# Copies that round weights and repeat keys shared between ScalarE and VectorE, with new PSUM banks and new orders, in a two-layer cross-attention on eight cores

## The chip, the cores and the metric

The kernel runs on the eight cores of one Trainium2 chip. Each core does half of the rows of one of four batches and exchanges nothing with the others. The metric is the device time in microseconds of the slowest core.

## What is computed

Two layers of cross-attention with the same context of 154 rows follow each other. The second has 16 heads of 64, a causal mask, an output projection, a residual and a layer norm.

```python
q = x @ Wq;  k = ctx @ Wk;  v = ctx @ Wv                  # layer 0, d = 256
y = softmax(q @ k.T * d ** -0.5) @ v + x
Qh, Kh, Vh = heads(y @ W_Q), heads(ctx @ W_K), heads(ctx @ W_V)      # layer 1
scores = Qh @ Kh.T / 8 + mask
out = y + merge(softmax(scores) @ Vh) @ W_O
return (out - mean(out)) * rsqrt(var(out) + 1e-5) * gamma + beta
```

x is (4, 1024, 256) and the context (4, 154, 256), both float32.

## The kernel before

A core has 512 rows (N) as four tiles of 128 (NT). The 154 keys are split into a main part of 128 and a tail of 26, padded to 32. To keep float32 precision at the faster rate, an operand of a matmul is split into two rounded parts, `hi` (a copy to fp32r) and `lo` (what is left); a product is three matmuls, hi·hi, hi·lo, lo·hi (`product`, L826). Small products on the first layer's path run in plain float32 (`whole`, L834).

Each engine runs a list of named steps, one table per engine in `ORDERS`; engines wait for each other by semaphores. Nothing else decides the order. The steps that the texts below speak of are:

- Layer 0: `keys0` (Wk times the context), `mix` (Wq times that), `scores0 t` for four tiles, `max0`, `exp0`, `inverse0`, `norm0` (softmax; `norm0` scales `probs0` in SBUF, L621), `values0_*`, `turn0 t` (transposes of probabilities, L894), `turn0_hi` / `turn0_lo` (the split of these, `pt0_main_hi` and `pt0_main_lo`), `y 0` and `y 1` (attention times values, two halves of 128 columns), `y_add` (plus x, L643), `y_hi`, `y_lo` (split of y).
- Layer 1, weights: `wq_hi c` and `wo_hi c` round a quarter of W_Q or W_O (128 x 512) from the buffer that the DMA filled; before, always on ScalarE (L407 through `split_wq`, `split_wo`). `wq_lo c`, `wo_lo c` take the rest on GpSimd (L376).
- Layer 1, heads in four groups g of four: `keys g`, `keys_hi g`, `keys_lo g`; `keys_twice g` repeats the rounded keys on the other 64 partitions (two copies of 64 x 308). `values h`, `values_tail`; `queries p` for eight pairs p of heads, `queries_hi`, `queries_lo`, `queries_twice`.
- 16 steps s = 4g + t: `scores s pair` (bank `scores0` or `scores1`), `max`, `exp` (L503), `inverse`, `norm s` (on GpSimd, L370), `turn s` (five transposes, L994 and L1000), `turned_out s` (copy to `pt_main`, ScalarE or VectorE), `tail_hi`, `tail_lo`, `attend_tail p`, `attend p`, `project p t` (into the sums of W_O), `keep t` (puts y into those sums, L922). The last group goes by halves. Then the layer norm on VectorE with three square roots on ScalarE.

A score matmul waits until the exponentials of the step before have emptied its bank, and an `exp s` waits for `norm s-3`, since `exps` is a ring of three. So maxima, exponentials and norms of three engines meter TensorE's list.

PSUM has eight banks of 128 x 512. For the early steps a table, `FIRST_BANKS`, says which bank each uses, and `free_bank` makes a step wait until the user before it is emptied. `warm` is a run of matmuls on zeros (WARM = 7) before the first data arrive. All loads are issued by SyncE in one queue, in the order of use (L320).

Counters of the copies are shared by all quarters, since one engine makes them in one order:

```python
def split_wq(c):
    pool.wait_ge(wq_hi, c + 1)
```

## Time and profile before

| what | us |
|---|---|
| median of 3 runs | 90.99 (90.96 to 91.28) |
| profiled execution | 91.18 |
| its span, slowest core (4) | 89.4 |
| spans of all cores | 88.3 to 89.4 |
| TensorE busy | 81.5 |
| TensorE weight loads | 65.5 |
| VectorE busy | 64.4 |
| ScalarE busy | 67.6 |
| GpSimd busy | 45.5 |

The time of a run holds some 1.8 us more than the span. Busy shares are averages over the whole span; in the profile by slices, the DMA queues are busy in the first quarter and at the very end, and TensorE's row shows 9 (90% or more) in nearly every slice from 12 us on. A busy TensorE is not one at its peak, since ends of matmuls are modelled; the distance from start to start is the better reading. PE is TensorE, DVE VectorE, ACT ScalarE, POOL GpSimd.

### The profile page before, as it was taken

What the parts mean: (1) busy time and instruction counts of PE and PEld (TensorE: products, weight loads), DVE (VectorE), ACT (ScalarE), POOL (GpSimd) and SP (SyncE); (2) the same over time, 40 slices, a digit from 0 to 9 for tenths busy, and PEclk for the clock granted to TensorE, in tenths of its full rate; (3) what the DMA queues carried; (4) which work ended last, traced back from release to release, by engine and by line L of the source; (5) the groups of instructions that cost most, each with busy time, mean ns of one, the idle gap of its engine ahead of it and who ended that gap; (6) DMA issues with size and microseconds to landing.
All of it is one profiled execution on the core that took longest, in us unless ns stands there. A gap on an engine that the chain in (4) does not pass through costs nothing.

```text
span 89.4 us, 1704 instructions; the slowest of 8 cores (88.3 to 89.4 us)
## 1 busy us (share of the span) xinstructions
PE 81.5 (91%) x538; PEld 65.5 (73%) x538; DVE 64.4 (72%) x151; ACT 67.6 (76%) x219; POOL 45.5 (51%) x65
## 2 busy tenths in 40 slices
...
DMA packets 2744, 6.63 MB, mean 74 GB/s; under 512 B 304, under 2 KB 944, under 8 KB 2736
## 3 DMA queue, kind: packets, MB, share of 16 engines
...
## 4 chain that ended last, share of the span: by engine, by line
PE 55%; DMA 11%; POOL 11%; DVE 10%; ACT 4%; issue 3%; SPq 3%
DMA wq_raw<-packed_dram 11%; PE job L826 11%; PE acc L826 8%; PE turned_main L994 7%; PE job L1028 7%; POOL probs L370 6%; PE scores L984 5%; PE scores L986 4%; SPq L320 3%; PE scores L826 2%; DVE yT L766 2%; DVE x_halves L751 2%; POOL wo_lo L376 2%; PE job L1005 2%; PE job L1007 2%
## 5 line engine op out<-in xcount | busy, mean ns | idle before, releaser
L370 POOL TENSOR_TENSOR probs<-exps,inv_sums 128x512 f32<-128x512 f32 (+1 forms) x32 | 21.6, 698 | 9.1 <-DVE inv_sums L697 8.8
L503 ACT ACTIVATE exps<-scores,neg_max 128x154 f32<-128x154 f32 x64 | 24.2, 391 | 1.7 <-DVE neg_max L691 1.2
L691 DVE TENSOR_REDUCE neg_max<-scores 128x2 f32<-128x308 f32 x32 | 15.0, 473 | 1.6 <-PE scores L986 0.5
L503 ACT ACTIVATION_READ_ACCUMULATOR exps<-scores,neg_max 128x1 f32 x64 | 13.2, 206 | 0.0
L994 PE MATMUL turned_main<-ident,probs 128*128 128x128 f32 x64 | 9.8, 276 | 0.8 <-ACT pt_main L407 0.5
L994 PEld LDWEIGHTS turned_main<-ident,probs 128*128 128x128 f32 x64 | 7.3, 140 | 2.4 <-issue 1.9
L392 POOL CAST cT_hi<-qT_hi 128x512 fp32r<-128x512 f32 (+1 forms) x4 | 2.3, 611 | 12.2 <-ACT qT_hi L407 12.2
L986 PE MATMUL scores<-keys_lo,qT_hi 128*128 128x308 f32 x24 | 8.3, 346 | 0.0
L376 POOL TENSOR_TENSOR wq_lo<-wq_raw,wq_hi 128x512 fp32r<-128x512 f32 x4 | 5.1, 1277 | 6.1 <-ACT wq_hi L407 6.1
L826 PE MATMUL acc<-wo_hi,cT_hi 128*128 128x256 f32 x24 | 7.0, 291 | 0.0
L407 ACT ACTIVATE pt_main<-turned_main 128x512 f32<-128x512 f32 x10 | 6.0, 600 | 1.3 <-PE turned_main L994 1.2
L603 DVE TENSOR_TENSOR cT_lo<-job,cT_hi 128x512 fp32r<-128x512 f32 (+1 forms) x10 | 5.7, 574 | 1.5 <-ACT cT_hi L407 1.5
L826 PE MATMUL acc<-wo_hi,cT_lo 128*128 128x256 f32 x24 | 6.7, 280 | 0.0
L826 PE MATMUL acc<-wo_lo,cT_hi 128*128 128x256 f32 x24 | 6.7, 280 | 0.0
L826 PE MATMUL job<-yT_hi,wq_hi 128*128 128x512 f32 x16 | 6.4, 403 | 0.1
L826 PE MATMUL job<-yT_hi,wq_lo 128*128 128x512 f32 x16 | 6.3, 394 | 0.0
L826 PE MATMUL job<-yT_lo,wq_hi 128*128 128x512 f32 x16 | 6.3, 391 | 0.0
L1028 PE MATMUL job<-pt_main,v_main 128*64 128x512 f32 x24 | 6.2, 613 | 0.0
L607 DVE COPY mix<-job 128x308 f32<-128x308 f32 x1 | 0.5, 479 | 7.5 <-PE job L834 7.5
L376 POOL TENSOR_TENSOR wo_lo<-wo_raw,wo_hi 128x512 fp32r<-128x512 f32 x4 | 5.1, 1281 | 0.9 <-ACT wo_hi L407 0.9
L407 ACT ACTIVATE cT_hi<-job 128x512 fp32r<-128x512 f32 (+1 forms) x10 | 5.1, 514 | 0.5 <-PE job L1028 0.5
L603 DVE TENSOR_TENSOR pt_tail<-turned_tail,pt_tail 64x512 fp32r<-64x512 f32 (+1 forms) x8 | 5.0, 622 | 0.4
...
## 6 DMA issues: line engine op xcount, KB each, us to landing
...
```

The costliest lines, as they stand in the source:

```text
L320: sp.dma_start(dst, rows).then_inc(into, 16)
L370: last = pool.tensor_tensor(dst, exps[:, s % RING, :, first:first + width], inv_sums[:, t, :].unsqueeze(2).broadcast_to([P, HG, width]), A ...
L376: return pool.tensor_tensor(dst, whole, hi.bitcast(F32), ALU.subtract)
L407: return act.activation(dst, src, ACT.Copy, scale=scale)
L503: last = act.activation(exps[:, s % RING, h, :], bank_of("scores", s, pair)[:, a * J:(a + 1) * J], ACT.Exp, bias=neg_max[:, t, h:h + 1], a ...
L603: return dve.tensor_tensor(dst, whole, hi.bitcast(F32), ALU.subtract)
L691: dve.tensor_reduce(neg_max[:, t, 2 * pair:2 * pair + 2], two, AX.X, ALU.max, negate=True)\
L826: last = pe.matmul(dst, a, b, start=start and k == 0 and m == 0, stop=stop and k == n - 1 and m == 2, skip_group_check=not (start and stop))
L984: pe.matmul(both[:, cols], stack(p)[:, a, rows], keys[0][:, p, cols], start=a == 0, stop=False, skip_group_check=True)
L986: pe.matmul(both, qT[0][:, p % 4, rows], keys[1][:, p, :], start=False, stop=True, skip_group_check=True).then_inc(scores_ready, 1)
L994: last = pe.transpose(bank_of("turn", s)[:, h * P:(h + 1) * P], probs[:, s % RING, h * JM:(h + 1) * JM], ident[:, :])
L1028: last = pe.matmul(rows[a * DK:(a + 1) * DK, :], v_main[:, (HG * g + h) * DK:(HG * g + h + 1) * DK], pt_main[:, g % 2, h, :], start=False, ...
```

## The change

Six of the eight copies that round weights move from ScalarE to VectorE (`wq_hi` 0, 1, 3 and `wo_hi` 0, 2, 3), and `keys_twice` 2 and 3 too. Since two engines now make them, each quarter has a semaphore of its own. `FIRST_BANKS` gives the early steps other banks. WARM goes from 7 to 8, and 2 and 3 matmuls of 64 columns on zeros follow `keys0` and `mix`. All four orders are new. Every copy still has 128 x 512 or 64 x 308 elements, and no matmul of the computation is added or dropped.

```diff
-WARM = 7
+WARM = 8
+FILL = {"keys0": 2, "mix": 3}
...
 FIRST_BANKS = {
-    ("warm",): "scores0", ("keys0",): "job0", ("mix",): "job1", ("values0_main",): "turned_main", ("values0_tail",): "turned_tail",
-    ("scores0", 0): "scores0", ("scores0", 1): "scores1", ("scores0", 2): "acc0", ("scores0", 3): "acc1",
-    ("turn0_main",): "scores0", ("turn0_tail",): "scores1", ("y", 0): "acc0", ("y", 1): "acc1",
-    ("keys", 0): "job0", ("keys", 1): "job1", ("keys", 2): "turned_main", ("keys", 3): "turned_tail",
-    ("values", 0): "turned_main", ("values", 1): "turned_tail", ("values_tail",): "turned_main",
+    ("keys0",): "job0", ("mix",): "job1", ("warm",): "scores0", ("keys", 0): "turned_main",
+    ("keys", 1): "turned_tail", ("keys", 2): "turned_tail", ("keys", 3): "acc1", ("scores0", 0): "turned_main",
+    ("scores0", 1): "acc0", ("scores0", 2): "scores0", ("scores0", 3): "job0", ("turn0_main",): "scores0",
+    ("turn0_tail",): "acc0", ("values", 0): "scores1", ("values", 1): "job1", ("values0_main",): "scores1",
+    ("values0_tail",): "turned_main", ("values_tail",): "turned_main", ("y", 0): "scores0", ("y", 1): "acc1",
 }
...
     "vector": """
-        mix_out, max0 0, max0 1, inverse0 0, max0 2, max0 3, norm0 0, inverse0 1, inverse0 2, norm0 1,
-        inverse0 3, norm0 2, norm0 3, values0_lo, turn0_lo, keys_lo 0, y_add 0, y_add 1, y_lo 0, y_lo 1,
...
+        mix_out, max0 0, max0 1, max0 2, inverse0 0, inverse0 1, norm0 0, inverse0 2, norm0 1, norm0 2,
+        max0 3, inverse0 3, wq_hi 0, norm0 3, wq_hi 1, values0_lo, turn0_lo, y_add 0, y_add 1, y_lo 0,
...
-        wq_hi, wq_lo, wo_hi, wo_lo = sem("wq_hi"), sem("wq_lo"), sem("wo_hi"), sem("wo_lo")
+        wq_hi, wo_hi = ([sem(f"{name}_hi{c}") for c in range(4)] for name in ("wq", "wo"))
+        wq_lo, wo_lo = sem("wq_lo"), sem("wo_lo")
...
-        keys_twice, q_twice = sem("keys_twice"), sem("q_twice")
+        keys_twice, q_twice = [sem(f"keys_twice{g}") for g in range(G)], sem("q_twice")
...
+            def split_wq(c):
+                dve.wait_ge(wq_in[c // 2], 16)
+                cols, part = slice(c * D, (c + 1) * D), slice(c % 2 * D, (c % 2 + 1) * D)
+                dve.tensor_copy(wq_s[0][:, :, cols], wq_raw[c // 2][:, :, part]).then_inc(wq_hi[c], 1)
...
+            def repeat_keys(g):
+
+                dve.wait_ge(keys_hi, g + 1)
+                for a in range(2):
+                    cols = slice(a * J, (a + 1) * J)
+                    dve.tensor_copy(keys[0][pair_rows(1 - a), 2 * g:2 * g + 2, cols],
+                                    keys[0][pair_rows(a), 2 * g:2 * g + 2, cols].bitcast(F32))\
+                       .then_inc(keys_twice[g], 1)
...
+            def stay_warm(behind):
+
+                for _ in range(FILL[behind]):
+                    pe.matmul(bank_of("warm")[:, 0:DK], zeros, zeros[:, 0:DK], start=True, stop=True)
...
-                if t == 3:
+                if t != 1:
                     free_bank("acc", ACC_OF[t])
...
-                        pe.wait_ge(keys_twice, 2 * g)
+                        pe.wait_ge(keys_twice[g], 2)
```

What moved is best seen in the orders themselves. First VectorE, from the softmax of layer 0 to the split of its transposed probabilities (`L612` a maximum, `L617` a reciprocal, `L621` a `norm0`, `L654` a `wq_hi`). Before:

```order
L612 TENSOR_REDUCE neg_max0<-acc1 128x1
L621 TENSOR_SCALAR probs0<-probs0,inv_sums0 128x154
L617 RECIPROCAL inv_sums0<-sums0 128x1 x2
L621 TENSOR_SCALAR probs0<-probs0,inv_sums0 128x154
L617 RECIPROCAL inv_sums0<-sums0 128x1
L621 TENSOR_SCALAR probs0<-probs0,inv_sums0 128x154 x2
L603 TENSOR_TENSOR v0_main_lo<-turned_main,v0_main_hi 128x256
L603 TENSOR_TENSOR v0_tail<-turned_tail,v0_tail 32x256
L603 TENSOR_TENSOR pt0_main_lo<-scores0,pt0_main_hi 128x512
```

The same place in the changed kernel:

```order
L621 TENSOR_SCALAR probs0<-probs0,inv_sums0 128x154 x2
L612 TENSOR_REDUCE neg_max0<-job0 128x1
L617 RECIPROCAL inv_sums0<-sums0 128x1
L654 CAST wq_hi<-wq_raw0 128x2x256
L621 TENSOR_SCALAR probs0<-probs0,inv_sums0 128x154
L654 CAST wq_hi<-wq_raw0 128x2x256
L603 TENSOR_TENSOR v0_main_lo<-scores1,v0_main_hi 128x256
L603 TENSOR_TENSOR v0_tail<-turned_main,v0_tail 32x256
L603 TENSOR_TENSOR pt0_main_lo<-scores0,pt0_main_hi 128x512
```

The last maximum has moved behind the third `norm0`, and the two copies of W_Q stand around the fourth `norm0`, ahead of `values0_lo` and `turn0_lo`.

TensorE behind `y 0`, before (`L922` is `keep 0`, `L834` with 154 columns `keys 2` and `keys 3`):

```order
L907 MATMUL acc1<-pt0_tail,v0_tail 128x512
L834 MATMUL turned_main<-head,pt_main 128x154 x4
L922 MATMUL acc0<-ident,yT 128x128 x2
L834 MATMUL turned_tail<-head,pt_main 128x154 x4
L826 MATMUL job0<-yT_hi,wq_hi 128x512
```

and now (`L859` with 512 columns is `values 0`):

```order
L939 MATMUL acc1<-pt0_tail,v0_tail 128x512
L859 MATMUL turned_tail<-head,pt_main 128x154 x4
L859 MATMUL scores1<-pt_main,head 128x512 x2
L851 MATMUL job0<-yT_hi,wq_hi 128x512
```

Ahead of `y 0` stands `keys 0` alone, where `keys 0` and `keys 1` stood; `keys 1` and `values 0` now lie between `y 1` and `queries 0`, and `keys 2`, `keys 3` and `keep 0` come later.

GpSimd from `wq_lo 0` on, before (`L370` twice is a `norm`, `L392` twice a `queries_twice`):

```order
L376 TENSOR_TENSOR wq_lo<-wq_raw0,wq_hi 128x2x256 x2
L392 CAST cT_hi<-qT_hi 128x512
L392 CAST cT_hi<-qT_hi 64x512
L370 TENSOR_TENSOR probs<-exps,inv_sums 128x512
L370 TENSOR_TENSOR probs<-exps,inv_sums 128x4x26
L376 TENSOR_TENSOR wq_lo<-wq_raw1,wq_hi 128x2x256
L392 CAST cT_lo<-qT_hi 128x512
L392 CAST cT_lo<-qT_hi 64x512
```

and now:

```order
L378 TENSOR_TENSOR wq_lo<-wq_raw0,wq_hi 128x2x256 x2
L378 TENSOR_TENSOR wq_lo<-wq_raw1,wq_hi 128x2x256
L372 TENSOR_TENSOR probs<-exps,inv_sums 128x512
L372 TENSOR_TENSOR probs<-exps,inv_sums 128x4x26
L378 TENSOR_TENSOR wo_lo<-wo_raw,wo_hi 128x512
L394 CAST cT_hi<-qT_hi 128x512
L394 CAST cT_hi<-qT_hi 64x512
L394 CAST cT_lo<-qT_hi 128x512
```

`wq_lo 2` has moved ahead of `norm 0`, and `wo_lo 1`, which stood ahead of `norm 3`, comes after `norm 8`.

## Rows read from the trace of the kernel before

**Rows 1.** cores view: span and granted TensorE clock of a core.
```profile
core 2: 88.3 us, clock 0.990
core 4: 89.4 us, clock 0.993
```

**Rows 2.** timeline, PE, first matmul of `queries 0`, core 2 and then core 4: start us, duration us, engine.
```profile
20.57 0.47 PE L826 MATMUL job<-yT_hi,wq_hi 128*128 128x512 f32 x1
21.78 0.47 PE L826 MATMUL job<-yT_hi,wq_hi 128*128 128x512 f32 x1
```

**Rows 3.** windows, core 4: stretch, length, busy us of each engine, granted clock, DMA.
```profile
31.00:36.00 5.00, 5.00 (x24) 3.32 (x23) 4.70 (x10) 4.96 (x21) 4.99 (x8) 1.00 0.00 0
```

**Rows 4.** timeline, PE, `keys0`, core 2 and then core 4.
```profile
4.52 1.35 PE L834 MATMUL job<-head 128*128 128x154 f32 x8
4.49 2.19 PE L834 MATMUL job<-head 128*128 128x154 f32 x8
```

**Rows 5.** timeline, PE, core 4, from `keys 0` to `keys 3`.
```profile
14.79 2.26 PE L834 MATMUL job<-head,pt_main 128*128 128x154 f32 x16
16.79 0.50 PE L826 MATMUL acc<-pt_main_hi,v_main_hi 128*128 128x512 f32 x1
18.75 1.21 PE L834 MATMUL turned_main<-head,pt_main 128*128 128x154 f32 x8
20.21 0.44 PE L922 MATMUL acc<-ident,yT 128*128 128x128 f32 x2 [0.25 <-DVE yT L643]
```

**Rows 6.** timeline, VectorE, core 4, from `norm0` to `y_lo`.
```profile
12.89 0.49 DVE L621 TENSOR_SCALAR probs<-probs,inv_sums 128x154 f32<-128x154 f32 x2
14.60 0.42 DVE L603 TENSOR_TENSOR v_main_lo<-turned_main,v_main_hi 128x256 fp32r<-128x256 f32 x1 [1.23 <-ACT v_main_hi L407]
15.87 0.69 DVE L603 TENSOR_TENSOR pt_main_lo<-scores,pt_main_hi 128x512 fp32r<-128x512 f32 x1 [0.39 <-ACT pt_main_hi L407]
17.87 0.97 DVE L656 SCALAR_TENSOR_TENSOR keys_lo<-job,keys_hi 64x308 fp32r<-64x308 f32 x2 [0.60 <-ACT keys_hi L407]
18.87 1.29 DVE L643 TENSOR_TENSOR yT<-acc,x_halves 128x512 f32<-128x512 f32 x2
20.38 1.29 DVE L603 TENSOR_TENSOR yT_lo<-yT,yT_hi 128x512 fp32r<-128x512 f32 x2 [0.23 <-ACT yT_hi L407]
```

**Rows 7.** timeline, ScalarE and GpSimd, core 4, first two copies of W_Q and their `lo` parts.
```profile
13.67 0.63 ACT L407 ACTIVATE wq_hi<-wq_raw 128x512 fp32r<-128x512 f32 x1 [0.89 <-DMA wq_raw<-packed_dram]
14.45 2.50 POOL L376 TENSOR_TENSOR wq_lo<-wq_raw,wq_hi 128x512 fp32r<-128x512 f32 x2 [6.06 <-ACT wq_hi L407]
```

**Rows 8.** groups by form, VectorE, core 4: form xcount, busy us, mean ns.
```profile
L712 DVE COPY pt_main<-turned_main 128x512 f32<-128x512 f32 x6 | 4.1, 684 | 0.1
L766 DVE SCALAR_TENSOR_TENSOR yT<-x_halves,rstd,affine_b 128x256 f32<-128x256 f32 x4 | 1.8, 480 | 0.1
L621 DVE TENSOR_SCALAR probs<-probs,inv_sums 128x154 f32<-128x154 f32 x4 | 1.1, 292 | 0.0
L607 DVE COPY mix<-job 128x308 f32<-128x308 f32 x1 | 0.5, 479 | 7.5 <-PE job L834 7.5
```

**Rows 9.** timeline, PE, core 4, `values 0`, then around `turn 2` and `turn 3`.
```profile
30.47 1.88 PE L834 MATMUL turned_main<-pt_main,head 128*128 128x512 f32 x4
39.48 0.63 PE L994 MATMUL turned_main<-ident,probs 128*128 128x128 f32 x4 [0.50 <-ACT pt_main L407]
40.27 0.45 PE L984 MATMUL scores<-keys_hi,cT_hi 128*128 128x154 f32 x2
41.20 0.66 PE L994 MATMUL turned_main<-ident,probs 128*128 128x128 f32 x4 [0.30 <-POOL probs L370]
```

**Rows 10.** timeline, GpSimd, core 4, `wo_lo 1`, `norm 3`.
```profile
38.56 1.27 POOL L376 TENSOR_TENSOR wo_lo<-wo_raw,wo_hi 128x512 fp32r<-128x512 f32 x1
39.79 1.36 POOL L370 TENSOR_TENSOR probs<-exps,inv_sums 128x512 f32<-128x512 f32 x2
```

**Rows 11.** timeline, VectorE, core 4, `max 6 1` and `max 7 0`.
```profile
45.39 0.96 DVE L691 TENSOR_REDUCE neg_max<-scores 128x2 f32<-128x308 f32 x2
```

More of the change, by code:

```diff
@@ L58 @@
         warm, keys0, mix, scores0 0, scores0 1, scores0 2, scores0 3, values0_main, turn0 0, turn0 1,
-        values0_tail, turn0 2, turn0 3, keys 0, keys 1, y 0, y 1, keys 2, keep 0, keys 3, queries 0,
-        queries 1, values_tail, scores 0 0, scores 0 1, queries 2, queries 3, scores 1 0, scores 1 1,
-        values 0, scores 2 0, scores 2 1, values 1, scores 3 0, scores 3 1, turn 0, queries 4, scores 4 0,
-        turn 1, scores 4 1, turn 2, scores 5 0, turn 3, scores 5 1, keep 1, keep 2, scores 6 0, queries 5,
@@ new lines @@
+        values0_tail, turn0 2, turn0 3, keys 0, y 0, y 1, keys 1, values 0, queries 0, queries 1,
+        values_tail, scores 0 0, scores 0 1, queries 2, keys 2, scores 1 0, scores 1 1, values 1,
+        scores 2 0, scores 2 1, queries 3, scores 3 0, scores 3 1, keys 3, turn 0, scores 4 0, keep 0,
+        scores 4 1, turn 1, queries 4, scores 5 0, turn 2, scores 5 1, turn 3, keep 1, scores 6 0,
+        queries 5, scores 6 1, attend_tail 0, turn 4, attend 0, scores 7 0, scores 7 1, queries 6,
@@ new lines @@
+        attend_tail 1, scores 8 0, turn 5, keep 2, scores 8 1, project 0 0, attend 1, scores 9 0, turn 6,
+        scores 9 1, project 0 1, project 0 2, project 1 2, turn 7, project 1 1, scores 10 0, scores 10 1,
+        queries 7, project 1 0, scores 11 0, attend_tail 2, scores 11 1, turn 8, attend 2, scores 12 0,
+        turn 9, scores 12 1, attend_tail 3, turn 10, attend 3, scores 13 0, project 2 1, project 2 0,
+        turn 11, scores 13 1, project 3 1, project 2 2, project 3 2, project 3 0, scores 14 0,
@@ L103 @@
     "gpsimd": """
[L104 to L107 removed]
+        wq_lo 0, wq_lo 1, wq_lo 2, norm 0, wo_lo 0, queries_twice 2, queries_twice 3, norm 1, norm 2,
+        norm 3, queries_twice 4, norm 4, wq_lo 3, queries_twice 5, norm 5, norm 6, norm 7, queries_twice 6,
```

100 lines of the change are left out of this document (51 added, 49 removed).

## The prediction

> **What bounds the kernel now.** I read the cores view first. The spans lie between 88.3 and 89.4 us [rows 1], and the spread is made early: the first matmul of `queries 0` starts at 20.57 us on core 2 and at 21.78 on core 4 [rows 2]. From there to the end of the span it is 67.7 and 67.6 us. So what follows `queries 0` is rigid, and the kernel is two pieces: the path to `queries 0`, and 67.6 us of TensorE's list with its waits and a fixed end. The profiled execution took 91.18 us for a span of 89.4, so 1.8 us lie around the span.
>
> The windows view says why the second piece is rigid. From 31 to 36 us TensorE, ScalarE and GpSimd are all full and VectorE is busy 4.70 of 5 us, at a granted clock of 1.00 [rows 3]. The timeline of TensorE then shows where it still waits: before `turn 2` (0.50 us, for a ScalarE copy), before `scores 5 0`, and before `turn 3` (0.30, for GpSimd) [rows 9]. From start to start, `turn 2` to `scores 5 0` takes 0.79 us and `scores 5 0` to `turn 3` takes 0.93; `turn 3`'s own matmuls cover 0.55 and `scores 5 0`'s 0.45. That is 0.24 and 0.48 us lost, and with some 0.65 before `turn 2` about 1.4 us. The cause is GpSimd's list, full until `norm 3` ends at 39.79 + 1.36 = 41.15 us, with `wo_lo 1` right before it [rows 10]. About 0.3 us more goes at `scores 0 1`, which waits for `queries_lo 1`: 1.7 us in all that orders can win there. Behind 42 us I find only small gaps.
>
> **The path to `queries 0`.** `y 0` starts at 16.79, as soon as `keys 0` and `keys 1` (2.00 us together) have passed [rows 5], while its operand `pt0_main_lo` was done at 15.87 + 0.69 = 16.56 [rows 6]. Then VectorE does `keys_lo 0` (17.87, 0.97 us) before `y_add 0` at 18.87, and `y_lo 1` ends at 20.38 + 1.29 = 21.67; `queries 0` starts 0.1 us later [rows 2, 6].
>
> Now the change, on core 4. `max0 3` stands behind `norm0 2`, so I place it at 12.95 instead of 11.94; `exp0 3` follows, `inverse0 3` is done at 14.0. The weights are there since 13.67 [rows 7], so `wq_hi 0` runs 14.0 to 14.4, `norm0 3` to 14.7 (it was done at 13.38 [rows 6]). `turn0 3` ends near 15.1, and ScalarE, now free of both `wq_hi` copies, takes it at once, as early as before. VectorE does `wq_hi 1` to 15.1, two `values0_lo` of 0.42, and `pt0_main_lo` (0.69) to 16.65 [rows 6]. `y 0` starts at 16.65, not 16.79; `keys 1` no longer stands ahead of it, but would only have filled an idle TensorE.
>
> `y 0` and `y 1` take 18.75 − 16.79 = 1.96 us [rows 5], to 18.6. On VectorE both `y_add` now come first, from 17.85, and `y_lo 1` ends at 20.75. TensorE fills this with `keys 1` (1.0) and `values 0`. The latter's four passes take 1.88 us to the last drain, 1.7 of them as issue time [rows 9]. So `queries 0` starts at 18.6 + 1.0 + 1.7 = 21.25 (rounded down for the overlap of the drains), behind its own list and no longer behind VectorE: **−0.53 us**.
>
> At that point the lists have done different work. Left over now are `keys 2` and `keys 3` (2.0) and `keep 0` (0.28, from 20.21 to the start of `keys 3`); done in advance is `values 0` (1.7) [rows 5, 9]: **+0.58 us**.
>
> **The copies.** No row before shows a copy on VectorE from SBUF to SBUF. Its costs come from forms. A copy out of PSUM takes 479 ns for 308 elements and 684 for 512: 1.0 ns each on about 170. The scaling of `probs` in SBUF, which also reads a scalar operand, takes 292 for 154, where a form with such an operand takes 480 for 256 [rows 8]. At 1.0 ns it would be 480 − 102 = 378; half a nanosecond for each of the 154 gives the measured value. So a single-source operation with both ends in SBUF runs at twice the rate, and a copy of 512 costs 0.43 us, one of 308 0.33. The upper end is the PSUM rate, 0.68 and 0.48. I take the lower, since the nearest row has the same placement of source and destination. On ScalarE a copy took 0.63 [rows 7].
>
> **The middle stage.** VectorE takes over `wq_hi 3`, `wo_hi 0`, `wo_hi 2` (3 × 0.43) and `keys_twice 2` (0.65) before `max 7 0`, and gives up two `turned_out` (net one of 0.68). Laid end to end from 20.75 with these durations, its list reaches the end of `max 7 0` near 46.3; in the kernel before that was 45.39 + 0.96 = 46.35 [rows 11], but now `queries_lo 5` (1.4 us) is already done by then. So VectorE has the room, with next to nothing left. GpSimd does `wq_lo 2` in its idle time before `norm 0`, and `wo_lo 1` (1.27) after `norm 8`; both stood ahead of `norm 3` before, and by my hand schedule `norm 3` ends at 39.2 instead of 41.15 [rows 10]. `turn 2` then finds its inputs, `turn 3` waits some 0.35 us for `turned_out 2`, `scores 0 1` some 0.1. Of 1.7 us of stalls 0.5 remain: **−1.2 us**. What is late next is VectorE's maxima from `max 5 0` to `max 12 1`, behind which the scores wait.
>
> **Two engines on one memory.** `wq_hi 1` is due at 14.7, when GpSimd has just been released into `wq_lo 0` (it starts 0.15 us after its copy ends; two of them take 2.50 us [rows 7]); `wq_hi 3` comes due during `wq_lo 2`, with some 0.85 us of it left. No row shows a copy of VectorE beside GpSimd, so the price runs from 0 to one whole GpSimd operation of 1.25 us at the first place, 0 to 0.85 at the second. I charge two hand-overs of 0.15: **+0.3 us**. The row nearest is `norm0`, which ran with GpSimd idle, and says nothing against zero; VectorE's list also has `norm0 3` and `wq_hi 1` back to back, so it need not let go between them.
>
> **Everything else** costs nothing here. One more warm-up matmul ends about when the head of the data arrives. The five fills of 64 columns stand in gaps in which TensorE waits for ScalarE or VectorE. The clock matters in `keys0`: eight passes took 1.35 us on core 2 and 2.19 on core 4 [rows 4], that is the engine at 2.4 GHz against mostly 1.2 GHz, though the granted clock reads 1.00. If the fills brought core 4 to core 2's pace, 0.84 us would go; the warm-up before already ran up to 0.4 us from `keys0` on both cores with different outcomes, so I take 0 and keep −0.84 as an end. The bank layout changes which step waits for which, and by my schedule each bank is emptied before its next user is due. The last group of projections and the norm keep their form.
>
> **Sum**: −0.53 + 0.58 − 1.2 + 0.3 = −0.85 us against 91.18, or 90.3. The median shown is 90.99, 0.2 below the profiled execution, so **90.1 us**. A measurement of this kernel can tell about 0.5% (0.45 us) from no change.
>
> **The rivals.**
> *VectorE's copies and GpSimd exclude each other* (slower). If a copy has to wait until GpSimd's running operation ends, `wq_hi 1` waits 1.25 us at 14.7, and `values0_lo`, `pt0_main_lo`, `y 0` and all of TensorE with them, since my schedule has no slack there; `wq_hi 3` adds up to 0.85 before `scores 0 1`. In place of the 0.3: −1.15 + 2.1 = +0.95, or 91.9 us. It decides from 0.85 us of waiting on. If VectorE keeps the memory from `norm0 3` through `wq_hi 1`, only the second is paid: −0.3, 90.7. For it: GpSimd and VectorE are both dense. Against it: nothing in this trace shows either engine slowed by the other. The Trainium skill states just this rule ("SBUF — State Buffer", section "SBUF: two separate sides"): VectorE in a two-port mode and GpSimd take a shared port pair in turn, and the later one blocks. By it the sum would be 90.7 or 91.9 and not 90.1; no run here shows it yet. The double rate above is what "VectorE: DVE Perf Modes" (its tier table) gives an fp32 copy in SBUF; the trace agrees for `norm0`, with 292 ns.
> *The copies run at PSUM's rate.* Then 0.25 us each: two before `pt0_main_lo`, about three that hold up `scores 0 1`, +1.2 us: 91.3, no change. Against it stands `norm0`'s row.
> *The stalls move.* VectorE, laid end to end, meets a real wait of 0.1 us a dozen times, and `scores` wait for maxima instead of for turns: the 1.2 us shrinks to nothing, 91.2 us.
>
> **How the numbers follow.** The forecast 0.40, its own range 89.3 to 90.7. Exclusion in full 0.22 (91.9); in part 0.15 (90.7, faster or same in equal shares). PSUM's rate 0.08 (same). Stalls moved 0.10 (same or slower). `keys0` sped up on all cores 0.05 (faster, 89.3). Faster: 0.37 of the forecast's 0.40, 0.08, 0.05: 0.50. Slower: 0.21 of the 0.22, and 0.05: 0.26. Same: the remaining 0.24. The range runs from the forecast with `keys0` or all stalls gained, 89.2, to exclusion, 91.9.
>
> **What would show it.** Right: `queries 0` near 21.3 us on the core with the latest data, `norm 3` ending near 39.2, copies on VectorE of 0.43 us, no wait of TensorE over 0.4 us between 25 and 42. Wrong: `wq_hi 1` starting a microsecond after `norm0 3`, or lasting 1.5 us; `y 0` behind 17.5; `scores` behind `max` in the waits view.

## The result, and the profile after

The changed kernel took 92.36 us (median of 5 runs, 92.07 to 92.5), the kernel before 91.28 us beside it (5 runs, 90.96 to 91.47): ratio 1.0123, 95% interval 1.0096 to 1.0150. It is slower by 1.1 us; 0.85 us less was forecast, and the time lies outside the range of 89.2 to 91.9 us. All ratios and times here are of executions in which no core was held up; in others, most of them of kernels without the fills (8 of e11's 12), one or two cores are some 2 to 4 us longer, and e13 and e15 below show where.

The cores view of the changed kernel, profiled execution (span 90.5 us):

```profile
core 0: 90.4 us, clock 1.000
core 1: 90.0 us, clock 0.999
core 4: 90.5 us, clock 0.997
```

Timeline of TensorE, core 4, the path to `queries 0` (start us, duration us, engine, line, operation; the idle time before it and what ended it in brackets). It answers to [rows 2, 5]:

```profile
14.14 0.33 PE L926 MATMUL scores<-ident,probs 128*128 128x128 f32 x1 [0.77 <-DVE probs L621]
...
15.35 1.28 PE L859 MATMUL turned_main<-head,pt_main 128*128 128x154 f32 x8 [0.77 <-DVE v_tail L603]
16.37 0.50 PE L851 MATMUL scores<-pt_main_hi,v_main_hi 128*128 128x512 f32 x1
...
21.33 0.39 PE L851 MATMUL job<-yT_lo,wq_hi 128*128 128x512 f32 x1
```

Timeline of VectorE, core 4, which answers to [rows 6]:

```profile
13.45 0.43 DVE L654 CAST wq_hi<-wq_raw 128x512 fp32r<-128x512 f32 x1 [0.85 <-DMA wq_raw<-packed_dram]
13.79 0.30 DVE L621 TENSOR_SCALAR probs<-probs,inv_sums 128x154 f32<-128x154 f32 x1
14.00 0.42 DVE L654 CAST wq_hi<-wq_raw 128x512 fp32r<-128x512 f32 x1
...
15.25 0.69 DVE L603 TENSOR_TENSOR pt_main_lo<-scores,pt_main_hi 128x512 fp32r<-128x512 f32 x1
...
21.67 1.28 DVE L654 CAST wq_hi<-wq_raw 128x512 fp32r<-128x512 f32 x1
22.87 0.42 DVE L659 CAST wo_hi<-wo_raw 128x512 fp32r<-128x512 f32 x1
...
39.49 0.17 DVE L716 RECIPROCAL inv_sums<-sums 128x4 f32<-128x4 f32 x1
39.69 1.39 DVE L676 CAST keys_hi<-keys_hi 64x308 fp32r<-64x308 f32 x2
...
52.50 1.39 DVE L676 CAST keys_hi<-keys_hi 64x308 fp32r<-64x308 f32 x2
...
60.74 0.89 DVE L659 CAST wo_hi<-wo_raw 128x512 fp32r<-128x512 f32 x1
```

Timeline of GpSimd, core 4, at the same places and at `norm 3` [rows 7, 10]:

```profile
14.03 2.75 POOL L378 TENSOR_TENSOR wq_lo<-wq_raw,wq_hi 128x512 fp32r<-128x512 f32 x2 [5.63 <-DVE wq_hi L654]
21.37 1.29 POOL L378 TENSOR_TENSOR wq_lo<-wq_raw,wq_hi 128x512 fp32r<-128x512 f32 x1 [4.59 <-ACT wq_hi L409]
...
39.74 1.57 POOL L372 TENSOR_TENSOR probs<-exps,inv_sums 128x512 f32<-128x512 f32 x2 [0.20 <-DVE inv_sums L716]
```

What is to be seen: a copy on VectorE takes 0.42 to 0.43 us when GpSimd rests and 0.89 to 1.28 when it works; `keys_twice` takes 1.39 for two, both times right behind the reciprocal that has just released a `norm`, which itself takes 1.57 instead of 1.36. `norm 3` ends at 39.74 + 1.57 = 41.31 us, where 39.2 was forecast. The waits view says who is waited for. Of the kernel before and of the changed one, core 4 (engine and line, what it waited for, us in total, times, longest; PEld is TensorE's loading of weights, and "issue" a wait that the profile puts down to no engine):

```profile
POOL probs L370 <- DVE inv_sums L697: 8.8, 6, 4.6
...
ACT exps L503 <- DVE neg_max L691: 1.2, 3, 0.8
PEld scores L984 <- issue: 3.2, 4, 0.8
PEld scores L984 <- ACT exps L503: 0.6, 2, 0.3
```

```profile
POOL probs L372 <- DVE inv_sums L716: 19.5, 9, 7.7
...
ACT exps L503 <- DVE neg_max L710: 3.4, 8, 0.9
PEld scores L1016 <- ACT exps L503: 3.2, 5, 0.8
PEld scores L1016 <- issue: 1.2, 2, 0.8
```

ScalarE and GpSimd now wait for VectorE: it is 68.9 us busy instead of 64.4, ScalarE 64.4 instead of 67.6, GpSimd 46.4 instead of 45.5. The weight loads of `scores` waited 3.8 us before and 4.4 now; 3.2 of these are now put down to an `exp`, where it was 0.6.

**Where the time went, by place.** I measure from the second matmul of `queries 0`, since the first starts on record at 20.72 us in the changed kernel and has a wait within its 0.77 us. From there to the end of the span it is 67.3 to 67.4 us on every core of the kernel before, and 68.8 to 68.9 on five cores of the changed kernel, 69.2 on cores 0 and 4, 69.5 on core 6. On core 4 that is 1.9 us more, and the matmul itself came 0.75 us earlier (21.33 for 22.08): together the 1.1 us. The table sets the start of a `turn` against the work listed ahead of it, from `queries 0` on: its rise from row to row is time that TensorE lost there. The work is counted with start-to-start times of the traces (in us: `queries` 1.39, `keys` 1.03, `values` 1.72, `values_tail` 1.10, `keep` 0.28, `turn` 0.50, `attend` 0.95, `attend_tail` 0.46, `project` 0.35, a half `attend` 0.50 and its tail 0.235, `scores` 0.43 in the first group of heads and 0.36 behind it); an error in one of them is nearly the same in every column. Core 4 where none is named.

```
lost by      before  after  after   e5    e6    e9    e10   e4    e8
                     core 2
turn 0        0.21   0.92   0.91   0.80  0.92  0.91  0.81  0.89  0.18
turn 3        1.84   1.77   1.77   1.67  2.39  2.38  2.28  1.64  1.60
turn 4        2.12   2.41   2.41   2.29  2.44  2.43  2.33  2.74  2.10
turn 6        2.57   2.98   2.99   2.87  3.01  3.00  2.90  3.32  2.55
turn 7        2.62   3.54   3.55   3.42  3.08  3.08  2.98  3.38  2.61
turn 9        3.00   3.91   3.93   3.81  3.46  3.45  3.36  4.50  2.99
turn 10       3.05   3.97   4.41   4.29  5.16  3.92  3.81  4.56  3.05
turn 15       3.96   4.72   5.16   5.00  5.89  4.69  4.61  5.31  3.95
```

The change lost 0.7 us more by `turn 0`, won 0.8 us back by `turn 3`, lost 0.35 by `turn 4`, 0.5 at `turn 7`, and 0.45 at `turn 10` on cores 0, 4 and 6 alone. To this come 0.6 us of work left over, and 0.1 us behind `turn 15` that the table does not place.

### The profile page after: what moved, and what is told of

The parts are those of the page before. It is cut to its first block, busy times and chain, and to the rows that moved or that the text cites. A ratio compares the mean times of both kernels' runs of the same rounds, so it can differ in the third digit from the quotient of the medians.

```text
span 90.5 us, 1730 instructions; the slowest of 8 cores (89.7 to 90.5 us)
## 1 busy us (share of the span) xinstructions
PE 82.3 (91%) x550; PEld 66.5 (73%) x550; DVE 68.9 (76%) x159; ACT 64.4 (71%) x211; POOL 46.4 (51%) x65
## 4 chain that ended last, share of the span: by engine, by line
PE 62%; DVE 18%; DMA 11%; issue 3%; SPq 3%; ACT 1%; ACTq 0%
DMA wq_raw<-packed_dram 11%; PE job L851 11%; PE acc L851 9%; PE turned_main L1026 6%; PE job L1060 5%; PE scores L851 5%; PE scores L1016 5%; PE scores L1018 4%; DVE keys_hi L676 3%; SPq L322 3%; PE turned_tail L859 2%; DVE yT L785 2%; DVE x_halves L770 2%; DVE neg_max L710 2%; PE job L859 2%
## 5 line engine op out<-in xcount | busy, mean ns | idle before, releaser
L372 POOL TENSOR_TENSOR probs<-exps,inv_sums 128x512 f32<-128x512 f32 (+1 forms) x32 | 22.0, 712 | 19.5 <-DVE inv_sums L716 19.5
L409 ACT ACTIVATE pt_main<-turned_main 128x512 f32<-128x512 f32 x12 | 7.2, 603 | 0.9 <-PE turned_main L1026 0.9
L851 PE MATMUL job<-yT_hi,wq_hi 128*128 128x512 f32 x16 | 6.9, 428 | 0.0
L851 PEld LDWEIGHTS acc<-wo_hi,cT_hi 128*128 128x128 f32 x24 | 4.5, 189 | 0.5 <-DVE cT_lo L603 0.4
```

The lines of the kernel that those rows point to most:

```text
L372: last = pool.tensor_tensor(dst, exps[:, s % RING, :, first:first + width], inv_sums[:, t, :].unsqueeze(2).broadcast_to([P, HG, width]), A ...
L409: return act.activation(dst, src, ACT.Copy, scale=scale)
L851: last = pe.matmul(dst, a, b, start=start and k == 0 and m == 0, stop=stop and k == n - 1 and m == 2, skip_group_check=not (start and stop))
```

## The experiments

**e1, e2: the path to `queries 0`.** In e1 `wq_hi 0` no longer stands in front of `norm0 3`:

```
-        max0 3, inverse0 3, wq_hi 0, norm0 3, wq_hi 1, values0_lo, turn0_lo, y_add 0, y_add 1, y_lo 0,
+        max0 3, inverse0 3, norm0 3, values0_lo, wq_hi 0, turn0_lo, wq_hi 1, y_add 0, y_add 1, y_lo 0,
```

> The changed kernel, with W_Q's first two copies moved on VectorE: wq_hi 0 behind values0_lo, wq_hi 1 behind turn0_lo. Theory W (the changed kernel loses time because VectorE waits 0.85 us for the rows of W_Q ahead of norm0 3, and the turns, the two copies pt_main and y stand behind it): norm0 3 starts near 12.7 instead of 13.79, y 0 near 15.0 instead of 16.37, queries 0 near 20.0 instead of 21.33, and the time falls by 1.0 to 1.3 us, to about 91.2. Theory C (from queries 0 on VectorE is the engine that sets the pace, so an earlier start is given back): queries 0 as early, time down by less than 0.5 us, VectorE without idle time behind it. Theory A (exclusion of VectorE's copies and GpSimd): nothing changes in the copies that pay, 92.3.

e2 changes one bank:

```
-    ("keys0",): "job0", ("mix",): "job1", ("warm",): "scores0", ("keys", 0): "turned_main",
+    ("keys0",): "job0", ("mix",): "job1", ("warm",): "scores0", ("keys", 0): "job1",
```

> The changed kernel, with keys 0 in bank job1 instead of turned_main, so that it does not wait for values0_lo. Theory B (that bank wait is what holds y back by 0.4 us): keys 0 starts near 14.6 instead of 15.35, y 0 at 15.95 instead of 16.37, queries 0 at 20.9 instead of 21.33, time down by 0.4 us, to 91.9. Theory C (VectorE sets the pace behind queries 0): queries 0 as early, time within 0.2 us of the changed kernel. Theory W: this wait is only the smaller part of the loss ahead of y, since turn0 3 still waits for norm0 3 until 14.1.

e1: ratio to the kernel before 1.0097 (1.0063 to 1.0131); e2: 1.0088 (1.0057 to 1.0118). The intervals of both overlap with that of the changed kernel; at best they are 0.3 us better. On core 4 e1 moved `y 0` from 16.37 to 15.28 and `queries 0` from 21.33 to 20.20, as theory W said; but the span fell only to 89.6 there, and core 1, whose `scores0` began at 9.26, still needed 90.1. Measured from a core's own first `scores0`, `y 0` comes 6.88 us later in all eight cores of e1. In the changed kernel that is 7.07 on core 0, and 8.03 on core 4, where W_Q landed late against an early `scores0`. So what e1 takes away costs two cores of the changed kernel 1.2 us and the others 0.2 to 0.5, and the slowest core sets the time. In e2 `y 0` comes 6.79 us behind `scores0` on five cores, 0.3 less than the 7.07 of core 0, which is theory B's direction; on the other three, where VectorE waited 0.5 to 0.7 us for W_Q, it is 7.5 to 7.8. What an early core gains is partly given back: from `queries 0` to the end it is 69.4 to 69.5 us on cores 0 and 4 of e1. The timelines of VectorE and ScalarE of e1, core 4, show the next thing that they meet (W_O's rows on VectorE, W_Q's second half on ScalarE):

```profile
21.54 0.85 DVE L660 CAST wo_hi<-wo_raw 128x512 fp32r<-128x512 f32 x1 [0.58 <-DMA wo_raw<-packed_dram]
```

```profile
20.05 0.63 ACT L410 ACTIVATE wq_hi<-wq_raw 128x512 fp32r<-128x512 f32 x1 [0.54 <-DMA wq_raw<-packed_dram]
```

**e3, e5: the meetings before `turn 0`.** e3 moves `wq_hi 3` behind `values_tail_lo`, away from `wq_lo 2`; e5 (from the changed kernel, not from e3) moves three copies:

```
-        y_lo 1, keys_lo 0, wq_hi 3, wo_hi 0, keys_lo 1, queries_lo 0, wo_hi 2, queries_lo 1, max 0 0,
-        max 0 1, values_tail_lo, max 1 0, inverse 0, max 1 1, keys_lo 2, inverse 1, max 2 0, max 2 1,
+        y_lo 1, keys_lo 0, keys_lo 1, wo_hi 0, queries_lo 0, wq_hi 3, queries_lo 1, max 0 0, max 0 1,
+        values_tail_lo, wo_hi 2, max 1 0, inverse 0, max 1 1, keys_lo 2, inverse 1, max 2 0, max 2 1,
```

> The changed kernel, with wq_hi 3 on VectorE moved from behind keys_lo 0 to behind values_tail_lo, where GpSimd has nothing to do. Theory A (VectorE's copies between SBUF tensors and GpSimd's work exclude each other): wq_hi 3 takes 0.42 us instead of 1.28, wo_hi 0, keys_lo 1 and queries_lo 0 come 0.9 to 1.3 us earlier, the wait of 0.44 us in front of scores 0 1 (26.04) goes, and the time falls by 0.3 to 0.5 us. Rival (the copy took 1.28 us for another reason, ScalarE reading the same rows for wq_hi 2 among them): it takes over 0.8 us in the new place as well, and the time stays.

> The changed kernel, with three copies on VectorE moved so that none runs beside wq_lo 2 of GpSimd: keys_lo 0, keys_lo 1, wo_hi 0, queries_lo 0, wq_hi 3, queries_lo 1, and wo_hi 2 behind values_tail_lo. Theory A (exclusion): each of the three takes 0.42 us, scores 0 1 no longer waits its 0.44 us, TensorE has lost about 0.45 us less by turn 0, time down by 0.4 us against the changed kernel if nothing later takes it back (91.9), and by 0.1 or nothing if it does. e3 has shown the one-copy version: the collision went over to wo_hi 0 and the time stayed. Rival (the stretch from queries 0 to turn 0 loses its 0.7 us because keys 2 and keys 3 now stand between scores): the stall goes, the loss by turn 0 stays above 0.8 us.

e3: 1.0132 (1.0086 to 1.0179), no gain. `wq_hi 3` took 0.43 us in its new place, as theory A said, and the rival fell. But `wo_hi 0` moved up into the gap and met `wq_lo 2` in its stead, on six of the eight cores (0.91 to 1.28 us). Timelines of VectorE and GpSimd, e3, core 4:

```profile
21.75 1.28 DVE L660 CAST wo_hi<-wo_raw 128x512 fp32r<-128x512 f32 x1
```

```profile
21.45 1.29 POOL L379 TENSOR_TENSOR wq_lo<-wq_raw,wq_hi 128x512 fp32r<-128x512 f32 x1 [4.59 <-ACT wq_hi L410]
```

In e5 all three took 0.42 us and the wait at `scores 0 1` went, yet by `turn 0` only 0.11 us of 0.7 came back (table): `scores 2 1` then waited 0.2 us instead. It took 92.32 to 92.55 us, which is the changed kernel's time; the kernel before took 90.82 and 91.44 beside it, two runs, too few for a ratio.

**e4: three copies back on ScalarE.**

```
scalar:  ... turned_out 2, keys_twice 2, exp 5 0 ... turned_out 6, keys_twice 3, exp 9 0 ... exp 11 1, wo_hi 3, turned_out 9 ...
vector:  without these three
```

> The changed kernel, with keys_twice 2, keys_twice 3 and wo_hi 3 back on ScalarE (behind turned_out 2, turned_out 6 and exp 11 1). Theory A + C (these three cost VectorE 3.7 us of its time, 2 us of it because GpSimd holds the memory, and VectorE sets the pace): norm 3, norm 8 take 1.36 us instead of 1.57, the idle time of ScalarE and GpSimd on VectorE's results shrinks, stalls at 41.36 and 63.15 shrink, time down by 0.7 to 1.2 us. Rival (ScalarE was the bound and the copies cost it 0.95, 0.95 and 0.63 us): time up by up to 1 us. Rival (only the order on TensorE matters): time within 0.3 us.

1.0170 (1.0132 to 1.0207), 0.4 us slower still (92.62 to 92.97 us against 92.07 to 92.50). These three meetings were gone (a `norm` took 1.36 again), but each `keys_twice` cost ScalarE 0.95 us ahead of an `exp`, and `wo_hi 3` 0.65, and `scores` wait for the `exp`. The timeline of TensorE of e4, core 4:

```profile
43.01 0.45 PE L1017 MATMUL scores<-keys_hi,cT_hi 128*128 128x154 f32 x2 [0.80 <-ACT exps L504]
```

So theory A + C in its simple form fell: to take work from VectorE is no gain where ScalarE is on the same chain.

**e6, e9: the price of one meeting.** e6 puts each `keys_twice` ahead of the reciprocal that releases the `norm`; e9 is e6 with `wo_hi 3` behind `max 8 0`:

```
 e6:   turned_out 1, keys_twice 2, inverse 3, inverse 4 ...  max 8 1, keys_twice 3, inverse 7, inverse 8 ...  max 11 1, wo_hi 3, queries_lo 7
 e9:   turned_out 1, keys_twice 2, inverse 3, inverse 4 ...  max 8 0, wo_hi 3, max 8 1, keys_twice 3, inverse 7 ...  max 11 1, queries_lo 7
```

> The changed kernel, with keys_twice 2 and keys_twice 3 on VectorE moved ahead of the reciprocal that releases GpSimd (inverse 3, inverse 7) instead of right behind it. Theory A (exclusion: behind the reciprocal the copy meets the norm that it has just released, every time): both take 0.65 us instead of 1.39, norm 3 and norm 8 1.36 instead of 1.57, VectorE gets 1.5 us of its time back; the stall of 0.39 us in front of project 1 1 (55.11) and of 0.5 us at scores 6 0 shrink, and the time falls by 0.3 to 0.6 us, to about 91.9. Rival (norm is what the turns wait for, and it now starts 0.65 us later each time): time the same or up by 0.3 us.

> e6_twice_first with one more move: wo_hi 3 on VectorE from behind max 11 1 to behind max 8 0 (near 51 us), where GpSimd waits over 2 us for inverse 7. In e6 this copy took 2.10 us beside wo_lo 2 and queries_twice 7 of GpSimd, and TensorE then waited 1.56 us. Theory A (exclusion): the copy takes 0.42 us, the wait goes, and from queries 0 to the end it is 1.5 to 1.7 us shorter than in e6, 68.5 to 68.8 us on an undisturbed core; that is 0.2 to 0.5 us less than the changed kernel. Rival (the order around step 10 and not the meeting made the wait): still over 70 us from queries 0 to the end.

e6 took 93.2 to 93.5 us, some 1.1 us more than the changed kernel. The two `keys_twice` took 0.66 us instead of 1.39, as theory A said, and the loss at `turn 7` went (table). But the schedule had moved, and `wo_hi 3` fell into two operations of GpSimd that follow one another. Timelines of VectorE, GpSimd and TensorE, e6, core 4:

```profile
60.34 2.10 DVE L660 CAST wo_hi<-wo_raw 128x512 fp32r<-128x512 f32 x1
62.47 1.39 DVE L604 TENSOR_TENSOR q_last<-job,qT_hi 64x512 fp32r<-64x512 f32 x2
```

```profile
59.78 1.26 POOL L379 TENSOR_TENSOR wo_lo<-wo_raw,wo_hi 128x512 fp32r<-128x512 f32 x1
60.99 1.17 POOL L395 CAST q_last<-qT_hi 128x512 fp32r<-128x512 f32 x2
```

```profile
63.97 0.42 PE L1017 MATMUL scores<-keys_hi,q_last 128*128 128x154 f32 x2 [1.39 <-DVE q_last L604]
```

A copy of 0.42 us took 2.10: it ended at 62.44, after GpSimd's second operation (62.16). TensorE stood still for 1.4 us. On six of the other cores the copy took 2.1 us as well, and on core 1, where it started earlier beside them and lasted into the next `norm`, 3.13. In e9 the same copy took 0.42 us and from `queries 0` to the end it was 68.75 us on core 4, not 70.2: theory A's number. Its ratio to the kernel before is 1.0118 (1.0075 to 1.0161), where the changed kernel's is 1.0123: no gain that can be told. The table says why: the 0.47 us won at `turn 7` are lost at `turn 10`, where `queries_lo 7` of VectorE now waits 0.6 us for `queries_twice 7`, that is for GpSimd's list. What stayed was that seven of the eight cores need 68.7 to 68.8 us, and none meets GpSimd at `wo_hi 3` as cores 0, 4 and 6 did; core 0 needs 69.0, lost ahead of `turn 0`.

The cores of the changed kernel made the same experiment by themselves. Timelines of VectorE and then GpSimd at `wo_hi 3`, core 0, and below core 1:

```profile
60.60 0.89 DVE L659 CAST wo_hi<-wo_raw 128x512 fp32r<-128x512 f32 x1
...
60.60 1.36 POOL L394 CAST q_last<-qT_hi 128x512 fp32r<-128x512 f32 x2
```

```profile
60.65 0.42 DVE L659 CAST wo_hi<-wo_raw 128x512 fp32r<-128x512 f32 x1
...
60.68 1.41 POOL L394 CAST q_last<-qT_hi 128x512 fp32r<-128x512 f32 x2
```

The same program; on core 1 the copy starts 0.03 us ahead of `queries_twice 7`, keeps its 0.42 us, and GpSimd takes 1.41 us for what is 1.16 alone; on core 0 they start together and both are longer. The other cores divide in the same way: 0.42 us on cores 2, 3, 5 and 7, which have leads of 0.01 to 0.02 us, and 0.89 on cores 4 and 6, which have none. From `queries 0` to the end core 0 needs 69.22 us, core 1 68.77.

**e7, e8: two of my own steps, each alone in the kernel before.** e7: `keys_lo 0` behind `y_lo 1`, `keys_hi 1` and `keys_twice 1` behind `y_hi 1`, `values0_tail` in `job1`, `keys 0` to `keys 3` in `turned_tail`, `turned_main`, `scores0`, `scores1`. e8:

```
-        wo_lo 1, norm 3, queries_twice 4, wq_lo 3, norm 4, queries_twice 5, norm 5, norm 6, norm 7,
-        queries_twice 6, norm 8, norm 9, queries_twice 7, norm 10, norm 11, norm 12, norm 13, wo_lo 2,
+        norm 3, queries_twice 4, wq_lo 3, norm 4, queries_twice 5, norm 5, norm 6, norm 7,
+        queries_twice 6, norm 8, wo_lo 1, norm 9, queries_twice 7, norm 10, norm 11, norm 12, norm 13,
```

> The kernel before, with one part of the change alone: keys_lo 0 of VectorE behind y_lo 1, keys_hi 1 and keys_twice 1 of ScalarE behind y_hi 1, and the banks of keys 0 to 3 and values0_tail laid out so that queries 0 does not wait for it. My own step as predicted (the path to queries 0 is what counts, 0.5 to 0.9 us earlier, all behind it rigid): queries 0 of a core with its weights at 13.7 near 21.0 instead of 21.78, time down by 0.7 us, ratio 0.992. Rival C (ScalarE from 15.3 and VectorE from 17.9 have no idle time up to exp 0 0, so their lists set the pace and not queries 0): queries 0 as early, exp 0 0 within 0.2 us of where it was, ratio 0.998 to 1.002.

> The kernel before, with one part of the change alone: GpSimd's wo_lo 1 behind norm 8 instead of ahead of norm 3. My own step as predicted (the stalls at turn 3 come from GpSimd's list): norm 3 ends near 39.9 instead of 41.15, the lost time between turn 2 and turn 3 goes, time down by 0.4 to 0.5 us, ratio 0.995. Rival (ScalarE and VectorE are full there, and the stall moves to a maximum or an exp): ratio 0.998 to 1.002.

Each has one time, 92.14 and 91.45 us, against 90.82 and 91.44 of the kernel before; that is too little for a ratio, so both are read from the cores of their profiled executions. In e7 `queries 0` came 11.9 us behind the first `scores0` of core 4 instead of 12.5, and from there to the end it took 69.53 us instead of 67.3: 2.2 us worse, 1.6 in all. ScalarE had waited for `yT` (0.94 and 0.30 us) and VectorE with it, and both lists, full until `exp 0 0` in the kernel before, were late by that: `exp 0 0` comes 19.5 us behind `scores0` (27.79 − 8.25) where it was 18.1. TensorE in e7, core 4:

```profile
25.06 0.38 PE L827 MATMUL scores<-keys_hi,qT_hi 128*128 128x308 f32 x1 [1.21 <-issue]
26.51 0.38 PE L827 MATMUL scores<-keys_hi,qT_hi 128*128 128x308 f32 x1 [0.79 <-issue]
```

Rival C had the mechanism and was too mild; its own numbers, 0.2 us for `exp 0 0` and no change in time, were missed. In e8 `norm 3` ended at 38.93 + 1.36 = 40.29 us, 18.5 behind `queries 0` where it was 19.1. It now waited 0.66 us for VectorE's reciprocal. `turn 3` came 0.24 us earlier, and by `turn 4` 0.02 of it was left (table). To the end: 67.2 to 67.3 us, less than 0.1 below the kernel before. The rival was right.

**e10, e14: no meeting at all.** e10 has the moves of e1, e5, e6 and e9 together; e14 is e10 with one swap (`max 2 0, inverse 1` for `inverse 1, max 2 0`).

> The changed kernel with every one of the eight moved copies on VectorE at a place where GpSimd has nothing to do or waits (the moves of e1, e5, e6 and e9 together). It prices all meetings of VectorE and GpSimd at once. Theory A alone (exclusion explains the result): each copy takes 0.42 or 0.65 us, and the kernel is as fast as before or faster, from queries 0 to the end 67.9 us or less. Theory C (the rest comes from work of TensorE left over, 0.33 us, and from small waits of scores on VectorE and ScalarE, which are full): copies as short, from queries 0 to the end 68.1 to 68.6 us, time 91.3 to 91.9 where the kernel before takes 91.0.

> e10_no_meeting with inverse 1 behind max 2 0 on VectorE instead of ahead of it. In e10 the reciprocal waits 0.33 us for exp 1 1 near 30.8, and max 2 0, exp 2 0, exp 2 1 and the bank of scores 3 1 stand behind it. Theory C (what the changed kernel loses between queries 0 and turn 0, 0.6 us by its milestones, comes from maxima that are late on VectorE): exp 2 0 0.2 to 0.3 us earlier, scores 3 1 no longer waits 0.2 us, from queries 0 to the end 68.4 us instead of 68.7. Rival (TensorE's own order there, with matmuls of keys and values between scores, makes it): exp 2 0 the same or earlier, turn 0 at the same time.

e10: 1.0051 (1.0026 to 1.0075), 91.72 us: by the ratios 0.65 us better than the changed kernel, and slower than before. No copy took over 0.43 us, no pair over 0.67. From `queries 0` to the end it is 68.6 to 68.8 us on six cores, just above theory C's 68.1 to 68.6, and 69.3 and 69.0 on cores 0 and 1, which lost 0.5 and 0.2 us more ahead of `turn 0`; the time is inside C's 91.3 to 91.9. A alone (67.9 or less) fell: without any meeting 1.3 us more than in the kernel before remain behind `queries 0`. The meetings themselves are worth 0.1 us against the five better cores of the changed kernel and 0.5 on core 4 (68.68 for 69.21). e14 brought `exp 2 0` 0.13 us closer to `queries 0` and `turn 0` 0.07, 1.0072 (1.0029 to 1.0116), no gain: that reciprocal was not what held `turn 0`.

**e11, e12: the moved copies where VectorE idles.** The kernel before with separate semaphores, and `wq_hi 0`, `wq_hi 1` of ScalarE on VectorE behind `norm0 3`; e12 with e8's move as well.

```
 scalar:  ... exp0 3, values0_hi, turn0_hi, keys_hi 0 ...
 vector:  ... norm0 2, norm0 3, wq_hi 0, wq_hi 1, values0_lo, turn0_lo, keys_lo 0 ...
```

> The orders and banks of the kernel before, with the separate semaphores of the changed one, and only wq_hi 0 and wq_hi 1 moved from ScalarE to VectorE, behind norm0 3, where VectorE waits 1.2 us for v_main_hi anyway. Theory (the moved copies pay where VectorE idles and ScalarE is dense): both take 0.42 us, pt_main_hi starts 0.3 us earlier, keys_hi, y and queries 0 follow by 0.2 to 0.4, ratio to the kernel before 0.996 to 0.998. Rival (y 0 stays behind keys 0 and keys 1 on TensorE at 16.79, so nothing moves): ratio 1.000. Rival A (wq_hi 1 meets wq_lo 0 and takes 1.3 us or more): y later by up to 0.5 us, ratio 1.003 to 1.006.

> e11_wq_vector with GpSimd's wo_lo 1 behind norm 8 as in e8_wo_late, which gave 0.05 to 0.1 us from queries 0 to the end. The sum of both: 0.3 to 0.45 us less than before, ratio 0.995 to 0.997. Rival: the two hide each other and it is e11 within 0.05 us.

e11: 0.9948 (0.9918 to 0.9978), 90.56 to 90.90 us: **faster than both kernels**, by 0.5 us from the kernel before, with four executions behind the number. Timelines of VectorE, ScalarE and TensorE, core 4:

```profile
13.38 0.76 DVE L654 CAST wq_hi<-wq_raw 128x512 fp32r<-128x512 f32 x2 [0.90 <-DMA wq_raw<-packed_dram]
```

```profile
15.85 1.74 ACT L409 ACTIVATE keys_hi<-job 64x308 fp32r<-64x308 f32 x4
```

```profile
15.89 0.50 PE L851 MATMUL acc<-pt_main_hi,v_main_hi 128*128 128x512 f32 x1
```

The two copies ran back to back, 0.76 us together, ahead of GpSimd's `wq_lo 0`. `y 0` stays 7.25 us behind the first `scores0`, as the rival said (7.22 before). But `keys_hi` starts ahead of it, `keys_lo 0` follows 0.85 us behind `y 0` (16.74) instead of 1.08 [rows 5, 6], and `y_add`, `y_lo` and `queries 0` with it: 12.3 us behind `scores0` on the six cores that ran `mix` in 1.29 us, instead of 12.5 to 12.75. Behind `queries 0` nothing changed (67.2 to 67.5 us). That explains 0.2 to 0.4 of the 0.47 us; the interval reaches down to 0.2. e12: 0.9954 (0.9909 to 0.9999), e11 again: `wo_lo 1` adds nothing.

**e13, e15: the warm-up and the fills.** e13 is e11 with them, e15 the changed kernel without.

```
-WARM = 7
-FILL = {"keys0": 0, "mix": 0}
+WARM = 8
+FILL = {"keys0": 2, "mix": 3}
```

> e11_wq_vector with the warm-up and the fills of the change (8 matmuls ahead of keys0, 2 behind it, 3 behind mix). In the profiled execution of e11 two cores ran keys0, mix and the first half of scores0 in 2.4 us each, where the other cores ran mix and scores0 in 1.3; no core of any kernel with the fills did so. Theory (the fills keep TensorE at 2.4 GHz through mix and scores0): every core has scores0 0 before 9.5 us, the profiled execution has a span of 88 to 89 us, the fastest runs are those of e11, ratio 0.994 to 0.998. Rival (the fills stand in the way of mix and scores0): scores0 0 later by 0.2 us on every core, ratio 0.997 to 1.000. Rival (chance): cores with 2.4 us for mix here as well.

> The changed kernel with the warm-up of before (7 matmuls) and no fills. It says what that part of the change is worth. Theory (the fills cost nothing and only matter on cores where TensorE would stay at 1.2 GHz in mix): scores0 0 within 0.1 us of the changed kernel on the cores that are fast, a profile with one or two cores whose mix takes 2.4 us is likely, ratio of undisturbed runs 1.012 as for the changed kernel. Rival (the fills cost time on the path, mix 0.2 us later): ratio 1.009 to 1.010.

e15: 1.0130 (1.0053 to 1.0207), the changed kernel's ratio; e13: 0.9982 (0.9960 to 1.0004), perhaps 0.3 us behind e11. By these ratios the fills gain nothing. What they do is seen in the profiled execution of e15, timelines of TensorE, core 1, and then core 0:

```profile
2.71 1.70 PE L872 MATMUL scores<-yT 128*128 128x128 f32 x7
4.91 2.42 PE L859 MATMUL job<-head 128*128 128x154 f32 x8 [0.50 <-DMA head<-packed_dram]
7.94 2.39 PE L859 MATMUL job<-keys,wq_s 128*128 128x154 f32 x8 [0.61 <-ACT keys L409]
10.90 1.40 PE L859 MATMUL turned_main<-mix,x_halves 128*128 128x154 f32 x4 [0.57 <-DVE mix L607]
```

```profile
4.35 1.43 PE L859 MATMUL job<-head 128*128 128x154 f32 x8
6.39 1.29 PE L859 MATMUL job<-keys,wq_s 128*128 128x154 f32 x8 [0.61 <-ACT keys L409]
```

Core 1 took 2.39 us for the `mix` that takes 1.29 elsewhere. From start to start its matmuls are 0.26 us apart and those of core 0 are 0.13, a ratio of two, as between the clock's two levels of 1.2 and 2.4 GHz; yet the granted clock reads 1.00 on both, so the level is read here from the distances. Core 1's span was 94.6 us, the other cores' at most 90.6. Without fills 6 of 48 cores in six profiled executions had such a `mix` (none of them in that of the kernel before), with them none of 88 in eleven. The warm-up of 8 matmuls came and went with the fills in e13 and e15, so no run parts the two.

## Why the prediction was wrong

**The path to `queries 0` (−0.53 us): right where W_Q's rows held nothing up, luck on core 4.** From a core's first `scores0` it takes 12.02 us on core 0 and at least 12.5 in the kernel before: `y 0` comes 0.17 us earlier and `queries 0` another 0.33, much as forecast. Cores that W_Q's rows held up took up to 13.05. On core 4 it took 12.99, 0.47 more than before; that `queries 0` came 0.75 us earlier there all the same is because `scores0` started at 8.34 us instead of 9.57, with a `keys0` of 1.24 us instead of 2.19 and x landed earlier, and I had put such a gain at nothing. My claim that "the bank layout changes which step waits for which, and by my schedule each bank is emptied before its next user is due" was wrong: `keys 0` waited 0.77 us for `values0_lo`, the release of `turned_main`, and `y 0` started 0.43 us after its operand was done at 15.94. I also had VectorE meet W_Q when it had landed; it waited 0.85 us for it, with `norm0 3` behind.

**The work left over (+0.58): right by count**: the stretch behind holds `keys 2`, `keys 3` and `keep 0` (2.3 us) for `values 0` (1.7). No run tries it alone.

**The copies (0.43 and 0.33 us): right.** 0.42 for 512 elements, 0.66 for the pair of 308, wherever GpSimd rests. The double rate that the Trainium skill gives an fp32 copy in SBUF ("VectorE: DVE Perf Modes", section "The perf-mode tier table") is thus shown here for the copy itself: 0.42 and 0.32 us for 512 and 308 elements are 0.5 ns for each further element, where a copy out of PSUM takes 1.0. (The working that led me to it was loose: half a nanosecond for each of 154 elements gives 301 ns, not the 292 of the row.)

**Two engines on one memory (+0.3): the rule right, the places wrong.** The place that I feared, `wq_hi 1`, cost nothing: VectorE kept the memory from `norm0 3` on, and GpSimd waited (2.75 us for 2.50), which is my rival's second form. `wq_hi 3` paid 0.86 us, as that form said, but TensorE got back only 0.1 when e5 took it away. But I looked at two copies of eight. `keys_twice 2` and `keys_twice 3` each stand behind the reciprocal that releases a `norm` and always paid 0.73 us, and `wo_hi 3` paid 0.47 on three cores. By places of the table that is 0.1 us before `turn 0`, 0.46 at `turn 7` and 0.45 at `turn 10`: 0.6 us on five cores and 1.0 on cores 0, 4 and 6. It is no sum that can be won back: in e9 the time went again at `turn 10`, and e10, with every meeting gone, needs only 0.1 us less behind `queries 0` than the five better cores, and 0.5 less than core 4. The rule that the Trainium skill states ("SBUF — State Buffer", section "SBUF: two separate sides"), that VectorE in such a mode and GpSimd take a shared port pair in turn, holds in this trace: 0.42 us became 0.89, 1.28, and 2.10 in e6, and went back to 0.42 each time that the copy was moved to where GpSimd rests. The rival of exclusion in full, 91.9 us, lies nearest to the measured time, but not by its own working: it had `wq_hi 1` wait 1.25 us, and that copy waited for nothing.

**The stalls saved (−1.2): the step that failed most.** `turn 1` to `turn 3` did get 0.8 us better. But 0.6 us was lost ahead of `turn 0` beyond the 0.1 of the meetings, and 0.35 at `turn 4`, so the net up to there is +0.2. In e10, where no meeting blurs it, TensorE has lost 0.65 us more by `turn 15` than in the kernel before (4.61 for 3.96): a miss of 1.85 us in this one term. I had laid GpSimd's list end to end and put `norm 3` at 39.2; it came at 41.31, since each `norm` first waits for a reciprocal of VectorE, and VectorE's list is where the copies had gone. I wrote that VectorE "has the room, with next to nothing left"; e8 shows that even with VectorE's list as before, 1.3 us taken off GpSimd ahead of `norm 3` gives less than 0.1 us at the end. "The stalls move" had 0.10 of my chances and priced that at no gain; it should have led. (By its own terms it comes to 91.3 us, not 91.2.)

**The frame was wrong too.** I called what follows `queries 0` rigid. It is not rigid but full: e7 brought `queries 0` forward by 0.6 us and lost 2.2 behind it; ScalarE had stood idle for `yT` for 1.24 us of these, and VectorE with it.

The sum with what was measured on core 4, by places: −0.75 (path, luck in it) + 0.6 (work) + 0.2 (stalls up to `turn 4`) + 1.0 (meetings) + 0.1 (not placed) = +1.15 us, for +1.1 us measured. By what the runs could take away it is another split: of the changed kernel's ratio, 1.0123, e10 takes away 0.0072, or 0.65 us, with the meetings and the wait for W_Q together; the other 0.5 us remain. Their cause is not shown: of the 0.6 us ahead of `turn 0`, e5 shows a wait of 0.2 us at `scores 2 1` that takes the place of the one removed; e14 excludes one reciprocal; the rest is spread over gaps of some 0.1 us, and no experiment puts a cause to them. The wait at `turn 4` was not taken apart either, and no run tried TensorE's new order alone, which stays a rival for all of this part.
